# Order tables of their own for the first and the last period, and two more banks for the up projection of the last graph

### What is the reference?

```python
def norm_relu(x): return jnp.maximum(_layernorm(x, axis=-1), 0.0)

h = norm_relu(x)                                   # layer 0: five groups of nodes, W1 256->512, W2 512->256
x = x + _L0_gnn_ref(h, adj, ...)
h = norm_relu(x)                                   # layer 1
x = x + einsum('bnm,bmo->bno', adj, einsum('bni,io->bno', h, weight1)) + bias1
h = norm_relu(x)                                   # layer 2
adj_norm = adj / (sum(adj, axis=-1, keepdims=True) + 1e-8)
h_neigh = einsum('bnm,bmf->bnf', adj_norm, h)
x = x + relu(einsum('bnk,ko->bno', concatenate([h, h_neigh], -1), weight2) + bias2)
h = norm_relu(x)                                   # layer 3
agg = epsilon * h + einsum('bnm,bmd->bnd', adj, h)
t = einsum('bnd,dh->bnh', agg, W1) + b1            # 256 -> 1024
t = silu(t * rsqrt(mean(t * t, -1, keepdims=True) + 1e-6) * rms_weight)
x = x + einsum('bnh,hd->bnd', t, W2) + b2          # 1024 -> 256
```

### Which lines change?

Two sets of tables, FIRST and LAST, are added. FIRST replaces the table for the two periods before the first full one and that one; LAST replaces it for the last full period and what was left after it, and there the number behind @ is counted back from the end (`@1` is the last graph). The periods between keep the table. In the last graph, chunks 1 and 3 of layer 3 use the PSUM banks RING, in which the products with the weights of layers 1 and 2 are formed, for `up`, the column sums and the broadcast, and the tile `blocks`, in which the adjacency arrives, for the hidden activations; the waits follow.

```diff
--- before.py
+++ after.py
@@ -286,6 +286,146 @@
+        FIRST = {
+            "sp": """
+                plain.0@0 plain.1@0 plain.2@0 ld.10@0 plain.3@0 ld.11@0 plain.4@0 ld.12@0 plain.5@0 ld.13@0 plain.6@0 ld.14@0
+                plain.7@0 ld.15@0 plain.8@0 ld.0@1 plain.9@0 ld.1@1 plain.10@0 plain.11@0 ld.2@1 plain.12@0 plain.13@0
+                plain.14@0 ld.3@1 plain.15@0 plain.0@1 plain.1@1 plain.2@1 plain.3@1 plain.4@1 plain.5@1 plain.6@1 plain.7@1
+                load_x.0@1 plain.8@1 plain.9@1 load_x.1@1 ld.4@1 plain.10@1 ld.5@1 ld.6@1 ld.7@1 ld.8@1 ld.9@1 ld.10@1 ld.11@1
...
+            """,
...
+            "act": """
+                rowsum.0@0 rowsum.1@0 adj_hi.8@0 h_hi.1.0@0 h_hi.1.1@0 rowsum.2@0 adj_hi.9@0 rowsum.3@0 h_hi.1.2@0 h_hi.1.3@0
+                h_hi.1.4@0 h_hi.1.5@0 adj_hi.10@0 rowsum.4@0 adj_hi.11@0 h_hi.1.6@0 rowsum.5@0 adj_hi.12@0 h_hi.1.7@0
+                rowsum.6@0 pt_hi.1.0.0@0 adj_hi.13@0 pt_hi.1.0.1@0 rowsum.7@0 adj_hi.14@0 rowsum.8@0 adj_hi.15@0 rowsum.9@0
+                rowsum.10@0 h_hi.2.0@0 pt_hi.1.1.0@0 pt_hi.1.1.1@0 rowsum.11@0 h_hi.2.1@0 rowsum.12@0 h_hi.2.2@0 rowsum.13@0
...
+            """,
+            "dve": """
+                turn.8@0 adj_lo.8@0 h_lo.1.0@0 norm.1.4@0 h_lo.1.1@0 turn.9@0 turn.10@0 h_lo.1.2@0 norm.1.5@0 adj_lo.9@0
+                h_lo.1.3@0 turn.11@0 h_lo.1.4@0 h_lo.1.5@0 norm.1.6@0 adj_lo.10@0 h_lo.1.6@0 norm.1.7@0 turn.12@0 adj_lo.11@0
...
+            """,
+            "pe": """
+                agg1.1.0.0@0 agg2.1.0@0 agg2.1.1@0 agg2.1.2@0 agg2.1.3@0 agg2.1.4@0 agg2.1.5@0 agg1.1.0.1@0 agg2.1.6@0
+                agg2.1.7@0 w.1.0.0@0 agg1.1.0.2@0 w.1.0.1@0 agg1.1.0.3@0 agg1.1.0.4@0 agg1.1.0.5@0 agg1.1.0.6@0 agg1.1.0.7@0
+                agg1.1.1.0@0 agg1.1.1.1@0 agg1.1.1.2@0 agg1.1.1.3@0 agg1.1.1.4@0 agg1.1.1.5@0 agg1.1.1.6@0 agg1.1.1.7@0
+                w.1.1.0@0 agg2.2.0@0 agg2.2.1@0 w.1.1.1@0 agg2.2.2@0 agg2.2.3@0 agg1.2.0.0@0 agg1.2.0.1@0 agg1.2.0.2@0
+                agg1.2.0.3@0 ht.0@0 agg2.2.4@0 agg2.2.5@0 ht.1@0 agg2.2.6@0 agg2.2.7@0 agg1.2.0.4@0 agg1.2.0.5@0 agg1.2.0.6@0
+                w.2.0.0@0 w.2.0.1@0 agg1.2.0.7@0 agg1.2.1.0@0 agg1.2.1.1@0 ht.2@0 agg1.2.1.2@0 agg1.2.1.3@0 agg1.2.1.4@0
...
+                agg1.3.0.0@0 agg2.3.3@0 agg2.3.4@0 agg2.3.5@0 agg2.3.6@0 agg2.3.7@0 agg1.3.0.1@0 agg1.3.0.2@0
+            """,
...
+        LAST = {
+            "sp": """
+                store.3@2 store.0@1 store.1@1 store.2@1 store.3@1
+            """,
...
+            "act": """
+                pt_hi.3.0.1@1 silu.3.2@2 fix_hi.6@1 silu.3.3@2 act_hi.3.1@2 act_hi.3.2@2 sq.0.0@1 hid.0.0@1 hid.0.1@1 sq.0.1@1
+                act_hi.3.3@2 sq.0.2@1 fix_hi.7@1 hid.0.2@1 sq.0.3@1 hid.0.3@1 hid.1.0@1 sq.1.0@1 hid.1.1@1 hid.1.2@1
+                silu.0.0@1 sq.1.1@1 silu.0.1@1 act_hi.0.0@1 sq.1.2@1 act_hi.0.1@1 sq.1.3@1 silu.0.2@1 pt_hi.3.1.0@1
+                pt_hi.3.1.1@1 hid.1.3@1 act_hi.0.2@1 silu.0.3@1 act_hi.0.3@1 sq.2.0@1 hid.2.0@1 sq.2.1@1 silu.1.0@1 hid.2.1@1
...
+            """,
...
+            "pe": """
+                down.3.0@3 agg1.3.0.3@2 up.0.0@2 agg1.3.0.4@2 up.0.1@2 up.0.2@2 down.3.1@3 agg1.3.0.5@2 agg1.3.0.6@2
+                down.3.2@3 agg1.3.0.7@2 up.0.3@2 agg1.3.1.0@2 down.3.3@3 agg1.3.1.1@2 agg1.3.1.2@2 agg1.3.1.3@2 sumsq.0@2
+                agg1.3.1.4@2 agg1.3.1.5@2 agg1.3.1.6@2 bcast.0@2 agg1.3.1.7@2 agg2.1.0@1 up.1.0@2 agg2.1.1@1 up.1.1@2
+                agg1.1.0.0@1 down.0.0@2 agg2.1.2@1 agg2.1.3@1 up.1.2@2 down.0.1@2 agg2.1.4@1 up.1.3@2 agg2.1.5@1 agg2.1.6@1
+                agg2.1.7@1 agg1.1.0.1@1 agg1.1.0.2@1 agg1.1.0.3@1 agg1.1.0.4@1 w.1.0.0@1 agg1.1.0.5@1 sumsq.1@2 down.0.2@2
+                agg1.1.0.6@1 w.1.0.1@1 agg1.1.0.7@1 agg1.1.1.0@1 agg1.1.1.1@1 bcast.1@2 agg1.1.1.2@1 agg1.1.1.3@1 agg1.1.1.4@1
...
+                bcast.2@2 up.3.0@2 agg1.2.1.3@1 agg1.2.1.4@1 agg1.2.1.5@1 agg1.2.1.6@1 agg1.2.1.7@1 up.3.1@2 up.3.2@2
+                down.2.0@2 w.2.1.0@1 w.2.1.1@1 up.3.3@2 agg2.3.0@1 down.2.1@2 agg1.3.0.0@1 down.2.2@2 sumsq.3@2 agg2.3.1@1
+                agg2.3.2@1 down.2.3@2 bcast.3@2 agg2.3.3@1 agg2.3.4@1 agg2.3.5@1 agg2.3.6@1 agg2.3.7@1 agg1.3.0.1@1 down.3.0@2
+                agg1.3.0.2@1 up.0.0@1 up.0.1@1 down.3.1@2 up.0.2@1 up.0.3@1 down.3.2@2 down.3.3@2 up.1.0@1 agg1.3.0.3@1
+                up.1.1@1 sumsq.0@1 up.1.2@1 agg1.3.0.4@1 bcast.0@1 agg1.3.0.5@1 agg1.3.0.6@1 agg1.3.0.7@1 agg1.3.1.0@1
+                agg1.3.1.1@1 agg1.3.1.2@1 up.1.3@1 agg1.3.1.3@1 agg1.3.1.4@1 agg1.3.1.5@1 agg1.3.1.6@1 agg1.3.1.7@1 down.0.0@1
+                sumsq.1@1 down.0.1@1 up.2.0@1 bcast.1@1 up.2.1@1 down.0.2@1 up.2.2@1 up.2.3@1 down.0.3@1 up.3.0@1 up.3.1@1
+                sumsq.2@1 down.1.0@1 bcast.2@1 up.3.2@1 down.1.1@1 down.1.2@1 up.3.3@1 down.1.3@1 down.2.0@1 sumsq.3@1
+                down.2.1@1 bcast.3@1 down.2.2@1 down.2.3@1 down.3.0@1 down.3.1@1 down.3.2@1 down.3.3@1
+            """,
...
@@ -306,16 +446,29 @@
         def run(engine, do):
 
             steps = steps_of(ORDER[engine])
-            begun = BEGUN[engine]
             ages = [age for _, age in steps]
-            for w in range(min(ages), B + max(ages)):
+            for step, g in steps_of(FIRST[engine]):
+                do(step, g)
+            for w in range(1, B - 1):
                 for step, age in steps:
                     g = w - age
-                    if 0 <= g < B and not (g == 0 and step in begun):
+                    if 0 <= g < B:
                         do(step, g)
+            for step, back in steps_of(LAST[engine]):
+                do(step, B - back)
 
         def bank(n, width=512):
             return ps[:, n, 0:width]
+
+        def last_graph(g):
+            return g == B - 1
+
+        def hid_of(g, c):
+
+
+            if last_graph(g) and c % 2:
+                return blocks[:, :, :].rearrange("p a (b n) -> p (a b) n", n=CH), RING
+            return hid, HID
 
         def agg_group(L, c, d):
             return 4 * (L - 1) + 2 * c + d
@@ -622,9 +775,14 @@
                     _, c, p = step
                     n = PAIRS * c + p
                     act.wait_ge(up_mm, upto(g, PAIRS * NC, n + 1))
-                    if g > 0 or c > 0:
+                    hid, banks = hid_of(g, c)
+                    if last_graph(g) and c == 1:
+                        act.wait_ge(adj_ok, upto(g, 2 * NT, 2 * NT))
+                    elif last_graph(g) and c > 1:
+                        act.wait_ge(act_ok, upto(g, PAIRS * NC, n - 2 * PAIRS + 1))
+                    elif g > 0 or c > 0:
                         act.wait_ge(act_ok, upto(g, PAIRS * NC, n - PAIRS + 1))
-                    src = bank(HID[p % 2]).rearrange("p (a b) -> p a b", b=CH)
+                    src = bank(banks[p % 2]).rearrange("p (a b) -> p a b", b=CH)
                     for q in range(2):
                         k = 2 * p + q
                         last = nc.scalar.activation(hid[:, k, :], src[:, q, :], ACT.Identity, bias=b1_col[:, k:k + 1])
@@ -635,7 +793,7 @@
                     act.wait_ge(up_mm, upto(g, PAIRS * NC, n + 1))
                     if g > 0 or n > 0:
                         act.wait_ge(sum_ok, upto(g, 2 * PAIRS * NC, 2 * n))
-                    src = bank(HID[p % 2]).rearrange("p (a b) -> p a b", b=CH)
+                    src = bank(hid_of(g, c)[1][p % 2]).rearrange("p (a b) -> p a b", b=CH)
                     for q in range(2):
                         k = 2 * p + q
                         last = nc.scalar.activation(sq[:, q, :], src[:, q, :], ACT.Square, bias=b1_col[:, k:k + 1])
@@ -886,7 +1046,7 @@
                     dve.wait_ge(col_mm, upto(g, NC, c + 1))
                     if g > 0 or c > 0:
                         dve.wait_ge(rms_ok, upto(g, NC, c))
-                    nc.vector.tensor_scalar(msq[:, :], bank(HID[0], 2), 1.0 / H, RMS_EPS, ALU.mult, ALU.add).then_inc(msq_ok, 1)
+                    nc.vector.tensor_scalar(msq[:, :], bank(hid_of(g, c)[1][0], 2), 1.0 / H, RMS_EPS, ALU.mult, ALU.add).then_inc(msq_ok, 1)
                 elif kind == "rms_rows":
                     c = step[1]
                     dve.wait_ge(rms_ok, upto(g, NC, c + 1))
@@ -897,12 +1057,14 @@
                     _, c, p = step
                     dve.wait_ge(bcast_mm, upto(g, NC, c + 1))
                     dve.wait_ge(hid_ok, upto(g, PAIRS * NC, PAIRS * c + p + 1))
+                    hid, banks = hid_of(g, c)
                     part = hid[:, 2 * p:2 * p + 2, :]
-                    nc.vector.tensor_tensor(part, part, bank(HID[1], CH).unsqueeze(1).broadcast_to([P, 2, CH]), ALU.mult).then_inc(scaled_ok, 1)
+                    nc.vector.tensor_tensor(part, part, bank(banks[1], CH).unsqueeze(1).broadcast_to([P, 2, CH]), ALU.mult).then_inc(scaled_ok, 1)
                 elif kind == "act_lo":
                     _, c, p = step
                     n = PAIRS * c + p
                     dve.wait_ge(act_hi_ok, upto(g, PAIRS * NC, n + 1))
+                    hid, banks = hid_of(g, c)
```

(130 more changed lines are left out.)

### What does the profiler show before the change?

The page is one execution under the profiler, slowest core; times in us unless marked ns, Lnnn a source line. Parts: engine busy times, 40 slices in busy tenths (PEclk is TensorE's granted clock), DMA queues, the critical chain, the costliest instruction groups (busy, mean ns, idle before and its releaser), DMA issues.

```text
span 2400.0 us, 43192 instructions
## 1 busy us (share of the span) xinstructions
PE 2260.7 (94%) x14084; PEld 2021.2 (84%) x14084; DVE 1708.6 (71%) x3673; ACT 1385.3 (58%) x3378; POOL 1054.3 (44%) x1368
## 2 busy tenths in 40 slices
PE   4719999999999999999999999999999999999997
PEld 3517798898989889898989889898988989898986
DVE  3425868777786868778686868778686877868654
ACT  1223656666565656656565656656564666656455
POOL 2013544444445445444544445444444544453442
PEclk9859999999999999999999999999999999999998
DMA  5332424233242424334242423324242433424000
GB/s 149 76 101 74 95 58 98 70 74 86 70 91 63 95 62 84 81 70 90 59 94 65 95 69 75 83 74 92 59 95 61 85 83 68 92 63 88 14 10 18
DMA packets 621924, 181.77 MB, mean 76 GB/s; under 512 B 548287, under 2 KB 587175, under 8 KB 621703
## 3 DMA queue, kind: packets, MB, share of 16 engines
q1 hardware_dynamic: 620551, 177.90, 32.9%
q0 software_dynamic: 480, 1.07, 0.2%
q10 hardware_dynamic: 672, 0.05, 0.0%
HBM read 161.50 MB, written 17.43 MB: 75 GB/s over the span
## 4 chain that ended last, share of the span: by engine, by line
PE 88%; DVE 4%; issue 3%; DMA 2%; ACT 2%; POOL 1%; SPq 0%; DVEq 0%; ACTq 0%; POOLq 0%
PE ps L975 28%; PE ps L977 27%; PE ps L976 27%; DMA plain<-in_adj 1%; PE ps L1036 1%; DVE y L826 1%; PE ps L962 1%; PE ps L1089 1%; PE ps L1081 1%; PE ps L953 1%; DVE blocks L780 1%; DVE h_lo L832 1%; DMA v_x<-in_x 1%; DVE sq_sum L894 1%; POOL sq_sum L507 0%
## 5 line engine op out<-in xcount | busy, mean ns | idle before, releaser
L975 PE MATMUL ps<-adj_hi,h_hi 128*128 128x512 f32 x1536 | 617.8, 402 | 68.7 <-DVE h_lo L832 68.4
L977 PE MATMUL ps<-adj_hi,h_lo 128*128 128x512 f32 x1536 | 608.2, 396 | 0.0
L976 PE MATMUL ps<-adj_lo,h_hi 128*128 128x512 f32 x1536 | 607.3, 395 | 0.0
L507 POOL TENSOR_TENSOR sq_sum<-sq_sum,sq 128x256 f32<-128x256 f32 x384 | 325.5, 848 | 246.3 <-ACT sq L641 230.4
L975 PEld LDWEIGHTS ps<-adj_hi,h_hi 128*128 128x128 f32 x1536 | 291.0, 189 | 120.6 <-issue 53.1
L977 PEld LDWEIGHTS ps<-adj_hi,h_lo 128*128 128x128 f32 x1536 | 288.9, 188 | 68.2
L976 PEld LDWEIGHTS ps<-adj_lo,h_hi 128*128 128x128 f32 x1536 | 291.3, 190 | 46.8
L975 PE MATMUL ps<-ac_hi,w_hi 128*128 128x256 f32 x1024 | 292.0, 285 | 6.2 <-ACT hid L630 3.5
L975 PE MATMUL ps<-w_hi,act_hi 128*128 128x256 f32 x1024 | 293.9, 287 | 2.1 <-DVE act_lo L906 2.1
L977 PE MATMUL ps<-w_hi,act_lo 128*128 128x256 f32 x1024 | 290.9, 284 | 0.0
L976 PE MATMUL ps<-w_lo,act_hi 128*128 128x256 f32 x1024 | 290.7, 284 | 0.0
(11 more groups left out here) (131 smaller groups left out, 5162.3 us busy)
## 6 DMA issues: line engine op xcount, KB each, us to landing
blocks<-in_adj SPq DMA_DIRECT2D x1024, 64.0 KB, 2.3
plain<-in_adj SPq DMA_DIRECT2D x256, 256.0 KB, 2.7
out_x<-tail SPq DMA_DIRECT2D x64, 256.0 KB, 2.3
x_rows<-in_x SPq DMA_DIRECT2D x16, 512.0 KB, 3.8
x_rows<-in_x SPq DMA_DIRECT2D x16, 384.0 KB
v_w<-in_L_gnn_W SPq DMA_DIRECT2D x10, 512.0 KB, 5.4
x_rows<-in_x SPq DMA_DIRECT2D x16, 103.0 KB
stage<-in_L_gnn_W SPq DMA_DIRECT2D x1, 1024.0 KB, 7.5
```

The costliest lines, as they stand in the source:

```text
L507: nc.gpsimd.tensor_tensor(sq_sum[:, :], sq_sum[:, :], sq[:, q, :], ALU.add).then_inc(sum_ok, 1)
L975: nc.tensor.matmul(o, w_hi, m_hi, start=start, stop=False, skip_group_check=skip)
L976: nc.tensor.matmul(o, w_hi, m_lo, start=False, stop=False, skip_group_check=skip)
L977: return nc.tensor.matmul(o, w_lo, m_hi, start=False, stop=stop, skip_group_check=skip)
```

### How long did it take before?

| | |
|---|---|
| time, median of 3 runs | 2402.57 us (2401.95 to 2404.59) |
| the profiled execution | 2401.84 us, span 2400.0 us |
| TensorE (PE) busy | 2260.7 us, 94% |
| VectorE (DVE), ScalarE (ACT), GpSimd (POOL) busy | 1708.6, 1385.3, 1054.3 us |
| TensorE busy from 400 to 800 us | 397.15 of 400 us |
| TensorE busy from 120 to 160 us | 0 of 40 us |
| chain that ended last, by engine | PE 88%, DVE 4%, issue 3%, DMA 2%, ACT 2% |

### Did it help?

Run time went down by 1.5%.

The kernel takes 2366.34 us, median of 4 runs (2364.42 to 2368.17), against 2403.05 us before (4 runs): ratio 0.9846, 95% interval 0.9831 to 0.9861, 36.7 us less. The profiled execution after spans 2364.7 us, 35.3 us less than the 2400.0 us before. TensorE does the same 14084 matmuls; its busy time went from 2260.7 to 2257.5 us.

The account below looks back on a forecast made before the run. The prediction took TensorE as nearly always busy in the middle, so time could move only at the two ends: 2402.6 - 17 (start) - 13 (end) = 2372.6 us. It predicted 2372 us, range 2358 to 2387.

Parts of the forecast that it names:

- 17 us at the start: First periods: of TensorE's 30 us earlier start, 17 us were booked as lasting gain.
- 13 us at the end: Last four windows: TensorE idles 19.2 us in all; a second pair of banks and second hid were booked at 13 us.
- TensorE starts near 140 us, 30 us earlier: Start: with two row sums instead of eleven before the first h_hi, layer 1's first matmul moves from 169.76 us.
- the sixteen row sums bind hs: Layer 2's degree scaling needs all sixteen row sums, the last estimated near 196 us, so not all 30 us stay.
- some 8: Start of layer 2: hs was to come only some 8 us before its present 203.98 us.
- Work had moved ahead of hs as expected: Start: about eleven aggregation units were to run before hs instead of after it, an estimated 8 to 9 us.
- The clock was named and not booked: End: the prediction noted TensorE's granted clock falling to 0.83 in the last four windows.
- ScalarE becomes the next limit: End: ScalarE, busy 42 of the last 80 us, was to limit next once TensorE's waits for the norm went.
- The prediction gave the end to the second pair of banks: End: a second pair of banks and second hid let the up projection run on during the previous chunk's norm; 13 us.

### Why was the prediction right, and where its sum was off?

The time was forecast at 2372 us, 2358 to 2387, and came out at 2366.34 us. The sum had 17 us at the start and 13 us at the end; the first came out somewhat smaller and the second larger, so part of the miss cancels in the total.

**Main cause.** Two independent waits of TensorE went away; the new start alone gave 13.4 us and the new end alone 22.7 us, where both together gave 36.7 us. At the start TensorE waited for eleven row sums and their loads, which stood ahead of the first h_hi in ScalarE's queue. With nine of them put back there, and the order of the loads with them, the first matmul came at 171.59 us instead of 142.41 us and the kernel took 2395.1 us, 28.8 us more than with the whole change; some of that is more than the start is worth, as the rest of the new first table came late with it. At the end TensorE stood at the norm of a chunk and at the only pair of PSUM banks, and the up projection of the next chunk could not run in that time. With the tables of the last period and the second pair, but the old start, the kernel took 2382.9 us against 2405.6 us.

**TensorE starts near 140 us, 30 us earlier: right.** The first matmul moved from 169.76 to 142.41 us, by 27.4 us. What ended last there was the load of x with its layer norm.

**17 us of it stay, because the sixteen row sums bind hs: the size was near, partly by luck.** The lead was 17.3 us at the first column sum and 16.2 us at the last transposes; with the new start and the old end it was 14.9 us there, and the kernel gained 13.4 us (ratio 0.9943, 0.9922 to 0.9963). Both parts of the 17 us came out otherwise. The prediction read the time of hs from its second pair; the first hs ran at 196.8 us before, and at 190.5 us after, right behind the degrees, so it gained 6.3 us rather than some 8. But hs did not hold TensorE before: the first two were done at 199.1 us, and TensorE came to their transposes only at 203.08 us. After the change it came there at 192.85 us, 10.2 us earlier, and waited 0.9 us for hs. Work had moved ahead of hs as expected, 30 matmuls, which made the way from there to the first column sum 7.0 us shorter rather than 8 to 9. 10.2 and 7.0 us make the 17 us. The other 10.1 us of the 27.4 went into 6.9 us more idle time, for the low parts of aggregations and of the normed input more than for hs, and 3.2 us more busy time.

**13 us at the end: too small; this is the term that was mis-sized.** It counted idle time alone, and that was near: TensorE's idle time in the last 80 us fell from 19.2 to 5.7 us, by 13.5 us. The clock was named and not booked. Before, the granted clock was 0.83, 0.83 and 0.89 in the last three 20 us; busy times of 15.57, 15.01 and 12.96 us with 0.17, 0.17 and 0.11 of the clock missing are 6.6 us of lost work, an estimate. After, the clock is 1.00 in all four windows. From the last transposes to the end TensorE was busy for 107.9 us before, with 724 matmuls at a mean clock of 0.93, and for 102.3 us after, with 734 at 1.00: 5.6 us less, though the new order has moved ten matmuls into the stretch. 13.5 + 5.6 = 19.1 us, which is what that stretch lost. By the medians the end is worth 22.7 us (new end, old start) to 23.4 us (whole change against new start, old end); some 2 us of that lie ahead of the last transposes, which came 1.8 us earlier with the new end alone, and the rest is not placed. No run held the clock apart from the idle time, so this split is read from the two traces. The clock's part also varies between executions: with the new start and the old end the same stretch had 20.8 us of idle time and 105.4 us busy at 0.96.

**ScalarE becomes the next limit: wrong.** It was busy for 55.9 of the last 80 us and TensorE for 74.3, and TensorE had no wait there that ScalarE ended. The chain of waits runs mostly through TensorE until some 19 us before the end; in those 19 us VectorE has 5.6 us of it and ScalarE 0.6.

**Banks or order?** The prediction gave the end to the second pair of banks. Neither the pair nor the order does much alone. From the last transposes to the end the traces have 126.2 us with the new start alone, 125.5 us with the new order added but one pair of banks (this order has ten matmuls more in the stretch), 125.2 us with the second pair but the old order, and 108.0 us with both. The whole kernels took 2389.7, 2387.1, 2382.8 and 2366.3 us; of the 6.9 us between the first and the third only 1.0 us is in that stretch, and these runs do not place the rest. One pair makes TensorE wait for `scale` at every later chunk (3.31 us at the longest, 9.1 us in all); the old order leaves it standing at the column sums (5.0 us in two waits) although the next chunk's banks are free. With one pair the up steps had to stand behind the norm, so this run tells what the pair permits, and not that no better order exists for one pair. What the second hidden tile is worth by itself was not tried.

The Trainium skill, Perfetto Trace Analysis, Identifying Performance Opportunities (Optimization Strategy), says that a gap which repeats on the engine that should be saturated can mean that SBUF or PSUM is too small for the next tile. The runs agree in part: TensorE stood 5.0 us at the column sums in the last 80 us before the change, the second pair of banks with the old order left these 5.0 us standing, and only the pair with an order that uses it took them away.

### What carries over to other kernels?

A software pipeline whose middle is full still has two ends that its steady table was not made for; look there for an in-order queue that does early what is needed late. A second buffer pays only if the queue reaches the work that it permits: here, in the stretch from the last transposes to the end, the buffer alone gave 1.0 us, the order alone 0.7 us, and both 18.2 us (6.9, 2.7 and 23.4 us by the medians of the whole kernels). When idle gaps of TensorE in a stretch are counted, add an estimate of what the clock costs, busy time times the missing clock of that stretch; here that gave 6.6 us, and TensorE's busy time fell by 5.6 us with ten matmuls more in the stretch.

### What did the hardware show that was not expected?

The clock fell only after TensorE had been idle for a while, and it stayed low when the work was back. In windows of 2 us near the end before the change (length, busy PE, PEld, DVE, ACT, POOL, then the granted clock):

```profile
2342.00:2344.00 2.00, 0.04 (x1) 0.04 (x1) 0.52 (x1) 1.76 (x5) 1.45 (x2) 1.00 0.00 0
2344.00:2346.00 2.00, 0.56 (x4) 0.48 (x4) 0.58 (x3) 0.00 (x0) 0.71 (x1) 0.61 0.00 0
...
2346.00:2348.00 2.00, 1.88 (x9) 1.88 (x10) 0.69 (x3) 0.00 (x0) 0.00 (x0) 0.50 0.00 0
2348.00:2350.00 2.00, 2.00 (x11) 2.00 (x11) 2.00 (x5) 1.87 (x5) 0.00 (x0) 0.50 0.00 0
```

TensorE was idle for most of 2342 to 2346 us and then ran at 0.50, 1.2 GHz. The timeline shows what that costs a matmul. At 0.50:

```profile
2349.06 0.41 PE L975 MATMUL ps<-w_hi,act_hi 128*128 128x256 f32 x1
2349.27 0.41 PE L976 MATMUL ps<-w_lo,act_hi 128*128 128x256 f32 x1
```

and at 1.00, 2.4 GHz:

```profile
2353.28 0.28 PE L975 MATMUL ps<-w_hi,act_hi 128*128 128x256 f32 x1
2353.40 0.28 PE L976 MATMUL ps<-w_lo,act_hi 128*128 128x256 f32 x1
```

From start to start the same form takes 0.21 us and 0.12 us. The Trainium skill, TensorE: Matmul & The Clock Gate, section "Wait — 56ns, not 53.3ns?", states N / 1.2 GHz for a matmul of N columns at the low clock and N / 2.4 GHz and about 2.5 ns at the high one, an estimate of 0.213 and 0.109 us for 256 columns. The trace agrees at the low clock and is some 0.01 us above it at the high one; no run here shows why.
